# The opening of an attention kernel: order of the first loads and of the weight fills

**Profiler page.** The page is one execution under the profiler, slowest core; times in us unless marked ns, Lnnn a source line. Parts: engine busy times, 40 slices in busy tenths (PEclk is TensorE's granted clock), DMA queues, the critical chain, the costliest instruction groups (busy, mean ns, idle before and its releaser), DMA issues.

```text
span 1820.9 us, 32354 instructions
## 1 busy us (share of the span) xinstructions
PE 1783.0 (98%) x10824; PEld 1548.9 (85%) x10824; DVE 1440.6 (79%) x2903; ACT 1466.4 (81%) x3196; POOL 362.7 (20%) x424
## 2 busy tenths in 40 slices
PE   7999899999999999999999999999999999999998
PEld 6888788777888888888888888888888888888877
DVE  5777677767888888888888888888888888888864
ACT  3688788767788888888888888888888888888883
POOL 0343333311120212121102211220212021201011
PEclk9999999999999999999999999999999999999999
DMA  5000200221114111412332132114211411131210
GB/s 129 1 2 2 40 2 2 39 51 32 38 39 118 40 39 39 110 39 46 73 79 47 39 98 51 39 39 111 46 41 39 119 39 39 40 95 39 49 29 24
DMA packets 136964, 90.18 MB, mean 50 GB/s; under 512 B 100128, under 2 KB 116384, under 8 KB 136800
## 3 DMA queue, kind: packets, MB, share of 16 engines
q1 hardware_dynamic: 134192, 87.77, 21.4%
q10 hardware_dynamic: 2608, 0.34, 0.2%
HBM read 11.08 MB, written 1.05 MB: 7 GB/s over the span
## 4 chain that ended last, share of the span: by engine, by line
PE 93%; SPq 2%; DVE 2%; DMA 1%; ACT 1%; issue 1%; POOL 0%; ACTq 0%; DVEq 0%
PE bank L1526 21%; PE bank L1552 11%; PE bank L1555 11%; PE bank L1553 11%; PE bank L1487 10%; PE bank L1443 6%; PE bank L1521 3%; PE bank L1293 3%; PE bank L1507 2%; PE bank L1483 2%; PE bank L1466 2%; PE bank L1464 2%; PE bank L1465 2%; PE bank L1508 2%; PE bank L1509 2%; SPq L511 1%
## 5 line engine op out<-in xcount | busy, mean ns | idle before, releaser
L1080 DVE TENSOR_REDUCE mxp<-bank 128x1 f32<-128x400 f32 (+1 forms) x1024 | 561.0, 569 | 163.8 <-PE bank L1487 148.9
L1099 DVE TENSOR_TENSOR p_lo<-p,p_hi 128x512 fp32r<-128x512 f32 (+1 forms) x960 | 671.9, 700 | 12.4 <-ACT p_hi L813 11.6
L812 ACT ACTIVATE p<-bank 128x512 f32<-128x512 f32 x960 | 587.5, 612 | 15.8 <-PE bank L1526 13.3
L813 ACT ACTIVATE p_hi<-bank 128x512 fp32r<-128x512 f32 x960 | 595.3, 620 | 0.0
L1487 PE MATMUL bank<-ct_hi,q_hi 96*128 96x400 f32 (+1 forms) x1024 | 319.5, 354 | 3.3 <-DVE mxp L1080 3.2
L1552 PE MATMUL bank<-p_hi,cn_hi 128*97 128x512 f32 x768 | 313.4, 408 | 0.4 <-ACT u_sb L728 0.4
L1555 PE MATMUL bank<-p_lo,cn_hi 128*97 128x512 f32 x768 | 302.9, 394 | 1.6 <-DVE p_lo L1099 1.5
L1553 PE MATMUL bank<-p_hi,cn_lo 128*97 128x512 f32 x768 | 302.3, 394 | 0.0
L677 POOL TENSOR_TENSOR o_sum<-o_sb,o_sum 128x256 f32<-128x256 f32 x112 | 89.3, 797 | 992.4 <-ACT o_sb L779 992.4
L1526 PE MATMUL bank<-q_lo,a_both 128*128 128x256 f32 x832 | 233.8, 281 | 0.0
L1526 PE MATMUL bank<-q_hi,x_new 128*128 128x256 f32 x832 | 233.7, 281 | 0.0
(11 more groups left out here) (142 smaller groups left out, 2800.9 us busy)
## 6 DMA issues: line engine op xcount, KB each, us to landing
x_new<-wt SPq DMA_DIRECT2D x128, 112.0 KB, 2.2
a_both<-wt SPq DMA_DIRECT2D x128, 112.0 KB, 2.2
x_new<-wt SPq DMA_DIRECT2D x128, 96.0 KB, 2.1
a_both<-wt SPq DMA_DIRECT2D x128, 96.0 KB, 2.1
x_new<-raw SPq DMA_DIRECT2D x24, 288.0 KB, 3.6
a_both<-raw SPq DMA_DIRECT2D x24, 288.0 KB, 3.3
craw<-in_ctx SPq DMA_DIRECT2D x8, 576.0 KB
q_hi<-negm SPq DMA_DIRECT2D x256, 0.5 KB, 2.0
```

The costliest lines, as they stand in the source:

```text
L812: nc.scalar.activation(p_32[0:kr, k, :], s_ps[bank][0:kr, :], ACT.Exp, scale=SCALE)
L813: nc.scalar.activation(p_hi[0:kr, k, :], s_ps[bank][0:kr, :], ACT.Exp, scale=SCALE).then_inc(s["exp_done"], 1)
L1080: v.tensor_reduce(mxp[:, k, n // 4, n % 4:n % 4 + 1], mx[n % len(mx)][:, 0:MXW[n % 4]], AX.X, ALU.max).then_inc(s["mx_read"], 1)
L1099: v.tensor_tensor(out=p_lo[0:kr, k, :], in0=p_32[0:kr, k, :], in1=p_hi[0:kr, k, :].bitcast(F32), op=ALU.subtract).then_inc(s["plo_done"], 1)
```

**Timings so far.**

| | before |
|---|---|
| median of 3 runs | 1823.32 us |
| profiled execution | 1822.64 us |
| its span in the profile | 1820.9 us |
| TensorE (PE) busy | 1783.0 us, 98% |
| weight loads (PEld) busy | 1548.9 us, 85% |
| ScalarE (ACT) busy | 1466.4 us, 81% |
| VectorE (DVE) busy | 1440.6 us, 79% |
| GpSimd (POOL) busy | 362.7 us, 20% |

**Computes.**

```python
def _attention(x, cond, wq, wk, wv, wo, bo):
    q = (x @ wq).reshape(B, Sq, N_HEADS, D_HEAD)      # 16 heads of 64
    k = (cond @ wk).reshape(B, Sk, N_HEADS, D_HEAD)
    v = (cond @ wv).reshape(B, Sk, N_HEADS, D_HEAD)
    attn = jax.nn.softmax(jnp.einsum('bqhd,bkhd->bhqk', q, k) * D_HEAD ** -0.5, axis=-1)
    out = jnp.einsum('bhqk,bkhd->bqhd', attn, v).reshape(B, Sq, N_HEADS * D_HEAD)
    return out @ wo + bo
h = _layernorm(x, g1, b1)
x = _attention(h, h, wq1, wk1, wv1, wo1, bo1) + x
h = _layernorm(x, g2, b2)
x = _attention(h, cond, wq2, wk2, wv2, wo2, bo2) + x
h = _layernorm(x, g3, b3)
a, gate = jnp.split(h @ w_ff1 + b_ff1, 2, axis=-1)
x = a * jax.nn.gelu(gate, approximate=False) @ w_ff2 + b_ff2 + x
```

**Patch.** ScalarE issues only x's first batch and then the two columns of the first norm; the other columns and the biases are issued by SyncE behind the three weight loads. Ahead of the queries TensorE makes fills 0 and 2, the transposes, two a_fills and fill 1; fill 3 stands at the end of the start list, and fill 4 with the last two a_fills (`LATE`) behind the first scores. ScalarE copies fill 2 instead of fill 1. SyncE waits for three fills before it loads wq2 (two before) and for four before it loads wk2 (as before).

```diff
--- before.py
+++ after.py
@@ -323,7 +323,9 @@
             p = [Pair(0, 0, n, NP_) for n in range(4)]
             q = [("q", (p[n], FIRST_Q[n])) for n in range(4)]
             return [q[0], q[1], ("mx", (p[0], range(2))), q[2], ("mx", (p[1], range(2))), q[3],
-                    ("mx", (p[2], range(2))), ("mx", (p[3], range(1))), ("wt1", 4), ("a1", 2), ("a1", 3)]
+                    ("mx", (p[2], range(2))), ("mx", (p[3], range(1))), ("wt1", 3)]
+
+        LATE = [("wt1", 4), ("a1", 2), ("a1", 3)]
 
         def plan(st, pr, last):
 
@@ -418,7 +420,8 @@
 
             return slice(pr.hp % 2 * W, pr.hp % 2 * W + W)
 
-        ACT_FILLS = (1, 3, 4)
+        W_ORDER = (0, 2, 1, 3, 4, 5)
+        ACT_FILLS = (2, 3, 4)
 
         def by_act(fill):
             return fill in ACT_FILLS
@@ -465,6 +468,11 @@
 
         block = stack.enter_context(nc.Block())
 
+
+        def load_norm(eng, i):
+
+            for t, n in ((gcol, "g"), (bcol, "b")):
+                eng.dma_start(t[:, i:i + 1], w[f"{n}{i + 1}"].rearrange("(p o) -> p o", o=1)).then_inc(gb_in[i], 16)
 
         def load_context(sp, b):
             full = (CT - 1) * P
@@ -588,12 +596,17 @@
         def _(sp):
             for i, n in enumerate(("wq1", "wk1", "wv1")):
                 sp.dma_start(raw[:, i, :], w[n]).then_inc(w_in[i], 16)
+            for i in (1, 2):
+                load_norm(sp, i)
+            for i, n in enumerate(("bo1", "bo2", "b_ff2")):
+                sp.dma_start(bo[:, i, :], w[n].rearrange("(o d) -> o d", o=1).to_broadcast([P, D])).then_inc(bias_in, 16)
+            sp.dma_start(bff1[:], w["b_ff1"].rearrange("(c p) -> p c", p=P)).then_inc(bias_in, 16)
             sp.dma_start(wo[:], w["wo1"].rearrange("(c p) d -> p c d", p=P)).then_inc(wo_in, 16)
             sp.dma_start(xs[:, QT:], x[1:B].rearrange("b (t p) d -> p (b t) d", p=P)).then_inc(x_in, 16)
             load_context(sp, 0)
 
             for i, n in enumerate(("wq2", "wk2")):
-                sp.wait_ge(w_ready, 2 * i + 2)
+                sp.wait_ge(w_ready, 3 + i)
                 sp.dma_start(raw[0:w[n].shape[0], i, :], w[n]).then_inc(w_in[i], 16)
             mrows(sp, SELF)
             mrows(sp, CROSS)
@@ -737,7 +750,7 @@
             def wt_copy(i):
                 if by_act(i):
                     m, k = i // 2, i % 2
-                    act.wait_ge(w_ready, i + 1)
+                    act.wait_ge(w_ready, W_ORDER.index(i) + 1)
                     copy(wt[:, m, 4 * k:4 * k + 4, :], bank_view(WT_PS[i], P)).then_inc(w_act, 1)
 
             def a_high(i):
@@ -860,6 +873,9 @@
                         a_high(arg)
                 for pr, t in first_tiles(st, LEAD_ACT):
                     exponentials(pr, t)
+                if st is SELF:
+                    for what, arg in LATE:
+                        wt_copy(arg) if what == "wt1" else a_high(arg)
                 if st is CROSS:
                     scale_out(S["self"], B * NP_ - 1)
                 pairs(act, st, body)
@@ -868,16 +884,9 @@
                     scale_out(s, B * NP_ - 2)
 
 
-            for i in (1, 2, 3):
-                act.dma_start(gcol[:, i - 1:i], w[f"g{i}"].rearrange("(p o) -> p o", o=1)).then_inc(gb_in[i - 1], 16)
-                act.dma_start(bcol[:, i - 1:i], w[f"b{i}"].rearrange("(p o) -> p o", o=1)).then_inc(gb_in[i - 1], 16)
-                if i == 1:
-                    act.dma_start(xs[:, 0:QT], x[0].rearrange("(t p) d -> p t d", p=P)).then_inc(x0_in, 16)
-            for i, n in enumerate(("bo1", "bo2", "b_ff2")):
-                act.dma_start(bo[:, i, :], w[n].rearrange("(o d) -> o d", o=1).to_broadcast([P, D])).then_inc(bias_in, 16)
-            act.dma_start(bff1[:], w["b_ff1"].rearrange("(c p) -> p c", p=P)).then_inc(bias_in, 16)
-            for i in range(4):
-                wt_copy(i)
+            act.dma_start(xs[:, 0:QT], x[0].rearrange("(t p) d -> p t d", p=P)).then_inc(x0_in, 16)
+            load_norm(act, 0)
+            wt_copy(2)
             z_parts(SELF, 0, 0, prep_ps)
             for i in range(2):
                 a_high(i)
@@ -936,7 +945,7 @@
             def wt_copy(i):
                 if not by_act(i):
                     m, k = i // 2, i % 2
-                    dve.wait_ge(w_ready, i + 1)
+                    dve.wait_ge(w_ready, W_ORDER.index(i) + 1)
                     v.tensor_copy(wt[:, m, 4 * k:4 * k + 4, :], bank_view(WT_PS[i], P)).then_inc(w_dve, 1)
 
             def a_low(i):
@@ -1164,10 +1173,12 @@
                         wt_copy(arg)
                     if what == "a1":
                         a_low(arg)
-                if st is SELF:
-                    make_mt(((2, 1), (3, 2)))
                 for pr, t in first_tiles(st, LEAD_DVE):
                     low_part(pr, t)
+                if st is SELF:
+                    for what, arg in LATE:
+                        wt_copy(arg) if what == "wt1" else a_low(arg)
+                    make_mt(((2, 1), (3, 2)))
                 if st is CROSS:
                     denominators(SELF, B * NP_ - 1)
                 pairs(dve, st, body)
@@ -1235,11 +1246,10 @@
             ln_stats(S["self"], row_tiles(0), 0, 0)
             wt_copy(0)
             ln_rows(S["self"], row_tiles(0), 0, 0)
-            for i in range(1, 4):
-                wt_copy(i)
             z_parts(SELF, 0, 0, prep_ps)
             for i in range(2):
                 a_low(i)
+            wt_copy(1)
             attention(SELF)
             attention(CROSS)
             feed_forward()
@@ -1327,9 +1337,11 @@
             def a_fill(i):
                 k = A_ORDER[i]
                 if i == 0:
+                    pe.wait_ge(w_act, 1)
+                    pe.wait_ge(w_dve, 1)
+                if i == 2:
                     pe.wait_ge(w_act, 2)
                     pe.wait_ge(w_dve, 2)
-                if i == 2:
                     pe.wait_ge(S["self"]["qlo_done"], 3)
                 if i == 3:
                     pe.wait_ge(S["self"]["qlo_done"], 4)
@@ -1656,8 +1668,14 @@
                         wt_fill(arg)
                     if what == "a1":
                         a_fill(arg)
+                if st is SELF:
+                    pe.wait_ge(w_act, 2)
+                    pe.wait_ge(w_dve, 2)
                 for pr, t in first_tiles(st, LEAD_PE):
                     scores(pr, t)
+                if st is SELF:
+                    for what, arg in LATE:
+                        wt_fill(arg) if what == "wt1" else a_fill(arg)
                 if st is CROSS:
                     outputs(SELF, B * NP_ - 1, NP_ - 1, B * NP_)
                     pe.wait_ge(s["qlo_done"], 2)
@@ -1716,11 +1734,12 @@
 
             pe.wait_ge(mt_made, 2)
             pe.wait_ge(consts, 3)
-            for i in range(4):
+            for i in W_ORDER[0:2]:
                 wt_fill(i)
             z_transposed(SELF, 0, 0, 0, 0, prep_ps)
             for i in range(2):
                 a_fill(i)
+            wt_fill(1)
             attention(SELF)
             attention(CROSS)
             feed_forward()
```

**Outcome.** Slower: a run takes 0.55% more time than it did.

| | before | after |
|---|---|---|
| median of 6 runs | 1823.28 us (1821.06 to 1825.84) | 1834.26 us (1832.52 to 1834.63) |
| ratio to before | | 1.0055, 95% interval 1.0044 to 1.0065 |
| span of the profiled execution | 1820.9 us | 1832.5 us |
| TensorE busy | 1783.0 us | 1788.6 us |

A forecast was written before the change was run, and what follows sets the result against it. The prediction took TensorE to bound the opening: queries gain about 1.9 us, but the wait for rows and the 2.7 us of later fills leave it about 4.4 us later altogether. It forecast 1827.5 us, range 1823.6 to 1830.8.

The forecast's parts named there:

- most of the gain is lost in this wait: Opening, SyncE: rows of maxima stand behind wk2's load, which waits for the fourth fill; about 4.4 us later altogether.
- The time changes by what the change adds to or takes from TensorE's idle time: Opening, 28 to 31 us: TensorE has no idle time and sets the end, so only its earlier idle time counts.
- Queries start near 15.5: Opening: two fills instead of four stand ahead, so queries start there instead of at 17.37, gaining about 1.9 us.
- mt was to come half a microsecond later: Opening loads: x now goes first on ScalarE's queue, which delays mt by half a microsecond.
- The slow first matmuls were taken to end in the early a_fills: Opening, ahead of the queries: early a_fills run partly at the slow rate; queries and maxima then take 8.1 us as before.
- Four row issues of about 0.6 us with 2.0 us of landing: SyncE, after the fourth fill at 24.5: wk2's issue of 0.45 us, then these rows, reach about 28.7.
- the second pair's rows: First scores: the third score waits a microsecond more for these rows; three scores end near 31.9, not 30.1.
- The 2.7 us of deferred fills still follow: Behind the first three scores: fills that filled TensorE's time until 27.99 before now come after the scores.
- the forecast shift of 4.4: End of the opening: scores ending near 31.9 instead of 30.1, plus 2.7 us of fills, about 4.4 us later altogether.

**Why the prediction was wrong.**

The direction was right (slower), the size was not: 4.2 us above 1823.3 were forecast and 11.0 measured, outside the range. The change delays the rows of maxima, moves weight fills and reorders the first loads; the forecast weighed an earlier start of the queries against a wait for the rows.

**The main cause is that the rows of maxima are held back.** SyncE's program is one sequence. The load of wk2 waits until the last fill of wk's block has been made, and the small transfers that carry the rows of maxima stand behind that load. Moving this fill from ahead of the queries to behind the maxima moved the rows from 21.6 to 28.6 us, and TensorE idled for 5.3 us. With only the rows issued ahead of that load the changed kernel took 1826.69 us, ratio 1.0007 to before (0.9997 to 1.0017), against 1.0055 as changed. With only one wait of SyncE moved in the kernel before, so that its rows began at 26.8 us, that kernel took 1830.62 us, 6.0 us more than before, ratio 1.0033. So the held rows are shown in both directions. The prediction named this mechanism, but its step "most of the gain is lost in this wait" was wrong: there was no gain, and the wait and what came with it cost far more.

**"The time changes by what the change adds to or takes from TensorE's idle time": this left out half.** Of the 11.6 us by which the span grew, 6.0 are idle time and 5.6 are busy time of the same matmuls. 4.8 of these 5.6 arise in the opening: TensorE is busy for 27.85 us up to the first product with the exponentials, against 23.04 before. There its matmuls ran longer at the slow rate of the start, and then at the lower clock behind the wait. The rate of the start differs between executions, as told below.

**"Queries start near 15.5", a gain of 1.9 us: wrong.** They started at 17.96, 2.5 us later than forecast and 0.6 us later than before. Two terms failed.

- mt was to come half a microsecond later. The norm's column landed 2.0 us later (7.98 against 5.96 us), and the fills began at 8.75 instead of 6.73. That is 1.5 of the 2.5 us. It was issued 0.6 us later and then took 6.26 us instead of 4.82. x's first batch stood ahead of it in the same queue; whether that batch or SyncE's loads caused the longer flight was not tried apart. With the new loads alone the kernel took 1825.73 us, ratio 1.0002 (0.9992 to 1.0011): later, but not to be measured at the end.
- The slow first matmuls were taken to end in the early a_fills. In the profiled execution of the changed kernel they went on to about 21 us. By subtraction the remaining 1.0 of the 2.5 us is this: the eight matmuls of the fill just ahead of the queries took 2.0 us, and those of the fill behind them 0.9. In the queries one matmul of 256 columns took 213 ns instead of about 117, and queries and maxima lasted 9.3 us instead of the 8.1 forecast.

The matmuls of the queries, in the changed kernel's timeline of TensorE:

```profile
19.39 0.41 PE L1476 MATMUL bank<-zt_hi,a_both 128*128 128x256 f32 x1
19.60 0.41 PE L1477 MATMUL bank<-zt_hi,a_both 128*128 128x256 f32 x1
...
21.42 0.28 PE L1477 MATMUL bank<-zt_hi,a_both 128*128 128x256 f32 x1
21.54 0.27 PE L1478 MATMUL bank<-zt_lo,a_both 128*128 128x256 f32 x1
```

The starts of the first two are 0.21 us apart, those of the last two 0.12, with the granted clock given as 1.00 throughout. The rate is to be read from the matmuls' spacing here. When it rises differs between executions: another kernel with the same TensorE program up to this point ran at the full rate from about 18.3 us, and one more from about 12. The order of the fills may matter too: in the three profiled executions with the old order the full rate came at about 13 us (12.8, 13.0 and 13.4), in the five with the new order at 12.0, 18.3, 18.5, 21.0 and 21.2. Whether the new order delays it was not tried by itself, so the share of the 1.0 us here and of the longer queries that belongs to the change stays open. The Trainium skill, in "TensorE: Matmul & The Clock Gate", section "Part 1: The HAM clock gate", says that the point at which the rate doubles differs from run to run. These traces agree.

**"Four row issues of about 0.6 us with 2.0 us of landing": mis-sized by 1.0 us.** From the end of the fill to the first score 4.2 us were forecast and 5.2 measured. The issues were sized about right: the first row's began 0.37 us behind the fill and the fourth's 1.9 us after that. The landing was not. Counted from the start of the issue, the four rows landed after a median of 2.9 us, the fourth of them after 2.8, and the score started 0.2 us later. With the rows issued ahead of wk2's 384 KB load they landed after 2.0 us, as in the kernel before. The 2.0 us of the forecast had been measured on rows without that load in front of them.

**Missing from the sum: the clock after the wait.** After 5.3 us without work the granted clock was 0.53 from 31 to 35 us (1.2 GHz for most of it), and the first three scores took 3.98 us instead of 2.20. The forecast had 3.2 us for them, for another reason (the second pair's rows). With extra matmuls in the wait the clock stayed at 1.00 and the fourth score came 1.3 us earlier, at 39.01. So this term is 1.3 us of the 10.2, since the second pair's rows would have held the third score anyway. In the kernel before with only its rows held back, the same three scores took 4.01 us, 1.8 more than before. By the same page of the Trainium skill, section "HAM oscillation — how this bites in real kernels", a wait for a DMA between matmuls can bring the clock down and the work behind it then starts at half rate; the trace agrees, with 0.53 behind the wait and 1.00 where it was filled.

**"The 2.7 us of deferred fills still follow": held.** Between the third and the fourth score lay 2.95 us of work, part of it at the lower clock. With these fills put back ahead of the scores the kernel took 1829.22 us, ratio 1.0026, and the fourth score followed 3.98 us after the first instead of 6.93. The forecast left out that the next queries then wait 0.33 us for the copies of the late a_fills.

Together: queries and the fill behind them ended 3.7 us later than forecast (28.18 against 24.5), the wait for rows was 1.0 longer, the three scores 0.8 and the deferred fills 0.25. That is 5.8 us on top of the forecast shift of 4.4, and it gives the 10.2 us at the fourth score.

**What to carry to other kernels.**

When a step is moved on one engine, follow its semaphore into every other engine's program, and look at what stands behind the wait there: here a load that nobody needed yet held up small transfers that the next matmuls did need. Work that can be deferred is best left where the engine would wait anyway; moved behind the wait, it is paid in addition. Where TensorE starts slow or waits long, compare its busy time too, and not only its idle time.

**What the runs showed of the hardware.**

- A small transfer from SBUF to SBUF (0.5 KB) landed a median 2.0 us after the start of its issue, and its issue held SyncE for 0.6 us. Four of them issued by SyncE right behind a 384 KB load landed after a median of 2.9 us in the changed kernel, and after 2.5 to 3.0 in the four other kernels that issue them there; in the three that do not, after 2.0. The first issue behind the load took between 0.58 and 1.12 us.
- The clock fell in a wait of only 2.69 us without a matmul: with the last fills put back ahead of the scores, the granted clock was 0.50 from 31 to 35 us. In the kernel before the change, gaps of 1.46 us and less (13 to 28 us) were followed by a granted clock of 1.00.
- At the start of the program matmuls ran at half rate although the records give 1.00. In the changed kernel that lasted from 8.75 to about 21 us with gaps of at most 0.3 us, and in the seven other executions it ended between about 12 and 21 us.
